# Lo parts on VectorE, another order of the drain, and unread products on TensorE

## The edit

`low` moves from GpSimd's list to VectorE's, at four points of a turn, and GpSimd signals the zeroed padding to TensorE by a semaphore of its own. The plan puts a whole scatter into gap B of a turn below 16, leaves gathers out of gaps C and D of turns 16 to 18, and opens the steps of the segment scattered in gap D of turn 17 at place 20 in place of 14 (place 8 of turn 18 in place of 2). ScalarE and VectorE get three small swaps. TensorE gets `keep_busy`: 64 products, whose results nothing reads, ahead of the first step of the last segment, and 3 behind each expert step from turn 17 on; at turn 17 it waits for the last relu of layer 3.

```diff
-                scatter_room = (4, 18, 4, 0)[gap] if t < NG else 26
+                scatter_room = (0, 26, 0, 0)[gap] if t < NG else 26
...
-                            open_from[s.no] = t * PLACES + (6 if t < NG + 3 else 12, 12, 12, 14)[gap]
+                            open_from[s.no] = t * PLACES + (6 if t < NG + 3 else 12, 12, 12, 20 if t == NG + 1 else 14)[gap]
...
                 if t >= NG and (gap == 1 or t >= NG + 3):
                     scatter()
                     gather()
-                elif t >= NG or gap == 0:
+                elif gap == 0:
                     gather()
                     scatter()
                 else:
                     scatter()
...
+            def low(k, i, free, count):
+
+                dve.wait_ge(norm_hi_ready[k], i + 1)
+                wait(dve, free, count)
+                for w in range(COLS[k]):
+                    last = dve.tensor_tensor(halves(k, 1)[:, w], full_of(k)[:, w], halves(k, 0)[:, w], ALU.subtract)
+                last.then_inc(norm_lo_ready[k], 1)
...
             norm_gains(0, 0, None, 0)
+            low(0, 0, conv_done[1], 0)
...
                 for s in routed_at(t, False):
                     choose(s)
+                if on(t - 1):
+                    low(2, t - 1, conv_done[3], (t - 1) * 2)
...
+                if on(t):
+                    low(1, t, conv_done[2], t * 2)
                 if on(t - 2):
                     gates(t - 2)
...
+                if on(t - 1):
+                    norm_shift(3, t - 1)
                 if on(t - 2):
                     mask(t - 2, 2)
                     mask(t - 2, 3)
-                if on(t - 1):
-                    norm_shift(3, t - 1)
+                if on(t + 1):
+                    low(0, t + 1, conv_done[1], t * 3 + 3)
...
                     norm_gains(3, t - 1, norm_lo_ready[1], t + 1 if on(t) else NG)
+                bias_results(t, 11)
+                if on(t - 1):
+                    low(3, t - 1, result_turned, t - 1)
                 for s in routed_at(t, True):
                     assign(s)
-                bias_results(t, 11)
...
                 evict(t, 0)
+                if on(t - 2):
+                    turned(t - 2)
                 if on(t - 3):
                     exp_in_place("gexp", exponent_steps_made, (t - 3) * 2 + 2, factor_ready, scale=-1.0)
-                if on(t - 2):
-                    turned(t - 2)
+                evict(t, 1)
                 if on(t - 1):
                     scale_rows(2, t - 1)
-                evict(t, 1)
                 evict(t, 2)
...
+                if on(t - 1):
+                    high(3, t - 1, result_turned, t - 1)
                 evict(t, 11)
                 if on(t - 2):
                     values(t - 2)
-                if on(t - 1):
-                    high(3, t - 1, result_turned, t - 1)
...
-            low(0, 0, conv_done[1], 0)
-
...
             for t in range(TURNS):
-                if on(t - 1):
-                    low(2, t - 1, conv_done[3], (t - 1) * 2)
-                move_rows(t, 0)
-                if on(t):
-                    low(1, t, conv_done[2], t * 2)
-                move_rows(t, 1)
-                if on(t + 1):
-                    low(0, t + 1, conv_done[1], t * 3 + 3)
-                move_rows(t, 2)
-                if on(t - 1):
-                    low(3, t - 1, result_turned, t - 1)
-                move_rows(t, 3)
+                for gap_ in range(4):
+                    move_rows(t, gap_)
...
+                    pe.wait_ge(padding_zeroed, k)
...
+            def keep_busy(count):
+
+                for _ in range(count):
+                    pe.matmul(conv_bank[0][:, :], w_hi[1][:, 0:128], w_hi[1][:, 0:512], start=True, stop=True)
...
                     hidden, turned_, result = STEPS[step]
+                    if turned_ == SEGS[-1].slot0:
+                        keep_busy(64)
...
+                    if t > NG:
+                        keep_busy(3)
...
+                if t == NG + 1:
+                    pe.wait_ge(relu_done[3], 2 * NG)
```

More of the change, by code:

```diff
@@ L343, in build @@
         patterns_made = sem("patterns_made")
+        padding_zeroed = sem("padding_zeroed")
         conv_weights_hi_made = sem("conv_weights_hi_made")
@@ L1393, in _ @@
                 pool.memset(v[:, :, 0:2], 0.0)
[L1394 to L1401, removed]
+                pool.memset(v[:, :, 2 + J:JP], 0.0).then_inc(padding_zeroed, 1)
             pool.iota(e_minus[:, :], pattern=[[1, E]], base=-E, channel_multiplier=0, allow_small_or_imprecise_dtypes=True)
```

## What the kernel has to compute

```python
h = relu(conv2d(layernorm(x), conv1)); h = relu(conv2d(layernorm(h), conv2)); h = relu(conv2d(layernorm(h), conv3))
h = layernorm(res(h)) @ out_w + out_b
h = concatenate([h, txt], axis=1)                  # (128, 205, 64)
h = h + attn(_layernorm(h))                        # scan over 205 tokens
y = _layernorm(h)
topk_vals, topk_idx = top_k(y @ gate_w + gate_b, 2)
moe = sum(softmax(topk_vals) * expert_out[topk_idx])   # relu(y @ w1 + b1) @ w2 + b2
h = h + layernorm(y + moe) * gamma + beta
```

## The kernel as it stood

| what | before |
|---|---|
| time, median of 3 runs (lowest to highest) | 2137.47 us (2134.16 to 2140.08) |
| the profiled execution: its time, its span | 2137.29 us, 2135.4 us |
| PE / DVE / ACT / POOL busy | 1738.0 / 1426.3 / 1219.7 / 1117.4 us |
| PE busy in 1121 to 1174 us, granted clock | 49.32 of 53 us, 1.00 |
| PE busy in 1922 to 1975 us, granted clock | 31.04 of 53 us, 0.56 |
| PE busy in 2029 to 2082 us, granted clock | 22.29 of 53 us, 0.50 |
| `low` on GpSimd: act x128, res x32 | 153.9 us (mean 1229 ns), 36.5 us (mean 1159 ns) |
| GpSimd issue of scatters x416, gathers x390 | 488.9 us (mean 1175 ns), 397.6 us (mean 1019 ns) |

### One profiled run, no edit

How to read it: one execution, slowest core, us unless ns; L and a number is a source line. 1 busy time by engine, 2 the same in 40 slices (tenths; PEclk the granted TensorE clock), 3 DMA queues, 4 the chain that set the end, 5 groups by cost and what they waited for, 6 DMA issues and landing times. The chain is left out here.

```text
span 2135.4 us, 33167 instructions
## 1 busy us (share of the span) xinstructions
PE 1738.0 (81%) x9872; PEld 1023.4 (48%) x9872; DVE 1426.3 (67%) x3080; ACT 1219.7 (57%) x2741; POOL 1117.4 (52%) x1036
## 2 busy tenths in 40 slices
PE   4689899899989999999999999989998775835440
PEld 1234444455555555555555555545555454625330
DVE  3343677858687979697978787878877663714124
ACT  2345576667676767575757585857577544423120
POOL 3121111626756666575748474847485755362745
PEclk9899999999999999999999999999997866655555
DMA  4000010334444445454444454535354544634621
GB/s 163 15 18 18 1 46 16 86 94 126 130 121 128 133 115 143 122 139 119 131 126 132 114 142 108 158 96 159 104 143 109 157 134 140 185 107 126 171 73 48
DMA packets 308435, 234.59 MB, mean 110 GB/s; under 512 B 98272, under 2 KB 290656, under 8 KB 308128
## 3 DMA queue, kind: packets, MB, share of 16 engines
q1 hardware_dynamic: 259528, 191.34, 31.8%
q0 software_dynamic: 26624, 26.93, 5.3%
q10 hardware_dynamic: 22104, 14.21, 2.5%
HBM read 169.67 MB, written 62.66 MB: 109 GB/s over the span
## 5 line engine op out<-in xcount | busy, mean ns | idle before, releaser
L1514 PE MATMUL conv_bank<-act,w_hi 128*128 128x512 f16 x2400 | 738.3, 390 | 57.0 <-POOL act L1400 40.3
L1453 POOL DMA_INDIRECT xs_dram<-rows,slot x416 | 488.9, 1175 | 208.7 <-issue 161.6
L1470 POOL DMA_INDIRECT got<-es_dram,slot x390 | 397.6, 1019 | 178.6 <-issue 115.9
L1514 PE MATMUL conv_bank<-act,w_lo 128*128 128x512 f16 x1200 | 465.4, 388 | 0.0
L1514 PEld LDWEIGHTS conv_bank<-act,w_hi 128*128 128x128 f16 x2400 | 235.1, 100 | 356.5 <-issue 91.1
L1400 POOL TENSOR_TENSOR act<-full,act 128x512 f16<-128x512 f32 x128 | 153.9, 1229 | 459.1 <-ACT act L1117 458.6
L1514 PEld LDWEIGHTS conv_bank<-act,w_lo 128*128 128x128 f16 x1200 | 118.9, 99 | 152.4 <-issue 12.7
L1255 ACT ACTIVATE xT<-double 128x256 f32<-128x256 f32 x176 | 66.3, 377 | 214.3 <-PE double L1623 207.4
L1623 PE MATMUL double<-expert,hid 128*128 128x64 f32 x1168 | 170.2, 296 | 0.0
L1623 PEld LDWEIGHTS double<-expert,hid 128*128 128x128 f32 x1168 | 165.6, 219 | 2.3 <-issue 1.1
L1259 ACT ACTIVATE hid<-double,expert 128x128 f32<-128x128 f32 x584 | 165.6, 374 | 0.0
(11 more groups left out here) (260 smaller groups left out, 3331.8 us busy)
## 6 DMA issues: line engine op xcount, KB each, us to landing
expert<-in_experts SPq DMA_DIRECT2D x560, 128.5 KB
x_tile<-xs_dram SPq DMA_DIRECT2D x176, 128.0 KB
es_dram<-o_tile SPq DMA_DIRECT2D x176, 128.0 KB
x_room<-in_x SPq DMA_DIRECT2D x16, 768.0 KB, 4.7
stream<-tok_dram SPq DMA_DIRECT2D x16, 768.0 KB
tok_dram<-tm SPq DMA_DIRECT2D x13, 576.0 KB
xs_dram<-rows,slot POOLq DMA_INDIRECT x416
got<-es_dram,slot POOLq DMA_INDIRECT x390
```

Source lines behind the costliest of these rows:

```text
L1453: pool.indirect_dma_start(xs_dram[s.no % XR], bass.IndirectOffsetOnAxis(ap=slot[0:p, s.no % GR, m, col:col + 1], axis=0), rows[0:p, rows_a ...
L1470: pool.indirect_dma_start(got[BUFFER[c]][0:p, col - first, m, :], None, es_dram[s.no % ER][0:s.slots * QR], bass.IndirectOffsetOnAxis(ap=s ...
L1514: mm = pe.matmul(dst, wt[k][:, o:o + T], src[:, half, w_in, :, kh:kh + J], start=(n == 0), stop=(n == last_n))
```

## On the chip

The kernel now needs 6.3% less time.

| | before | after |
|---|---|---|
| time, median (lowest to highest), 4 runs each | 2138.16 us (2134.16 to 2140.08) | 2002.10 us (2000.46 to 2007.39) |
| profiled execution: span | 2135.4 us | 1999.5 us |

The ratio is 0.937 (95% interval 0.9348 to 0.9393): 136 us faster, where 41 us were forecast.

The account below looks back on a forecast made before the run. TensorE, 93 to 94% busy, bounds the body, and from about 1655 us a chain sets the end; 25 (drain) + 8 (clock) + 8 (lo parts) = 41 us gives 2096 us, range 2052 to 2131 in 8 cases of 10.

Parts of the forecast that it names:

- 8 us for the filling: Start of the run: lo parts leave GpSimd, whose wait cost TensorE 40.3 us, for VectorE; 8 us gained.
- The body gains nothing: Body of the run: TensorE is busy 93 to 94%, only its waits count; the lo parts' move gains nothing there.
- 160 lo parts give VectorE 105 us more: VectorE's fixed order: about 0.65 us per lo part; 3.5 us delay per turn through 14 turns loses 49 us.
- the way to slower that the forecast named: VectorE's added lo parts delay scores and denominators: 49 us lost, drain gives 25 back, 2161 us; slower had chance 0.10.
- The drain's order gives 25 us: Drain: gathers behind the second-last segment's scatter, its steps opened behind the last group's logits; 25 us, the largest gain.
- some 30 us for the logits: Drain: without TensorE's 33.18 us stand for a token tile, the last group's logits come some 30 us sooner.
- the 5 us taken off behind them: Drain: the last scatter follows the logits' some 30 us, less GpSimd's time for postponed gathers, leaving 25 us.
- The unread products lift the clock and give back 8 us at the end: Last segment: clock rises from 0.50, step pitch falls from 4.04 to about 3 us; nine steps give some 8 us.
- about 1655: Time in us behind the last convolution, from which a chain from attention to the closing sets the end.

## Review

### Why the forecast had the side right and the size wrong

The kernel became 136 us faster (2138.2 to 2002.1 us), 41 us were forecast, and the time lies below the range given (2052 to 2131 us). The main cause of the outcome is the body, not the drain: 85 us were gained by turn 15 (its turned result came at 1520 us before, at 1435 us after), some 70 of them in the body and 15 in the filling of the pipe, and the forecast had 8 us for the filling and nothing for the body. Put into the kernel before by itself, the move of the lo parts (with the swaps on VectorE and the early hi part that go with it) gave 46 us and the two ScalarE swaps 37 us; of these, 43 and 40 us were there by turn 15, so that together they account for 83 of the 85. Taken out of the changed kernel, the drain's plan was worth 42 us and the unread products 2 us, which is within the uncertainty. That is 127 of the 136 us. The rest was not isolated, nor was the plan's whole scatter in gap B of the turns below 16.

- "The body gains nothing": this is the step that failed. It was argued from TensorE's busy share, 93 to 94%, with the remark that only what makes it wait counts there; but the waits were given no price, and the busy time was itself too long. TensorE's granted clock was 0.95 over eight turns of the body, that is, it stood at the lower of its two levels (1.2 and 2.4 GHz) for about 11 us of each turn (0.05 / 0.5 of 110.8 us), in a body with short waits in every turn: 2.5 us for VectorE's normaliser and, behind place 1, 1.7 us ahead of an expert step and 1.3 us for ScalarE's copy of the turned result. In the changed kernel, where the first two are gone and the third is 0.4 us, it stood at 1.00, the same products took 30.6 us less in eight turns, and the waits and other idle time were 23.4 us less: 54 us. The waits stood in the trace of before, 19.9 us for the normaliser and 13.2 us ahead of the expert step in these turns.
- The two parts of that gain work differently. With the lo parts moved alone, TensorE's busy time in the eight turns fell by 7 us and its idle time by 17 us, and the clock was 0.96; with the ScalarE swaps alone, busy time fell by 21 us and idle time by 5 us, and the clock was 0.99. So most of the lost clock belongs to the pair of waits behind place 1 (1.1 and 1.7 us in one turn, with 1.6 us of work between them), and the 2.5 us for the normaliser cost mainly themselves.
- "160 lo parts give VectorE 105 us more": each cost 0.683 us, so about 109 us, as estimated. What was missed is that GpSimd's subtraction held VectorE up while it ran. Beside three of them an addition over 16 columns took 3.58 us in place of 0.17, once in each of the eight turns. With the lo parts moved and nothing else but what goes with them, VectorE's busy time in eight turns fell from 720.07 to 700.71 us in spite of 54.6 us of new work: 0.92 us of hold for each. The reverse shows it as well: ten subtractions per turn given back to GpSimd, on weights, with a result that nobody reads, cost the changed kernel 92 us, and TensorE waited up to 5.0 us a turn for the normaliser again. So the way to slower that the forecast named had the wrong sign.
- The ScalarE swaps were not weighed in the forecast, which put them at nothing. They are two exchanges of lines: the copy of the turned result ahead of an exponential, and the eviction of place 1 ahead of eight scalings (3.2 us). With them alone TensorE's two waits behind place 1 went from the list and the kernel took 2099.6 us.
- "The drain's order gives 25 us": the mechanism was right, the term too small. The 33.18 us wait for a token tile ahead of the last group's tokens went, and from turn 17's result to the last logits the time fell from 194 to 166 us. With the old order and opening put back the wait was 29.49 us again, the logits came 35 us later (1831.86 against 1796.48 us) and the kernel was 42 us slower. So the some 30 us for the logits were about right; the 5 us taken off behind them, for the postponed gathers, were wrong, since 6 us more were gained there than the logits' 35. Part of that is a wait: GpSimd's gathers of the second-last segment stood 7.53 us for VectorE in the changed kernel, and 19.82 us with the opening alone put back. (The last convolution product began at 1679.4 us before, and not at about 1655 as the forecast has it; no term rests on this.)
- "The unread products lift the clock and give back 8 us at the end": they lifted it, from 0.51 to 0.68 behind the last logits, and the steps' pitch fell from 4.05 to 2.69 us where they ran at the higher level, as forecast. The time did not move, 2003.9 against 2002.1 us, because the last gathers stand in GpSimd's line behind those of the segment before, and the product that they need had already ended 15 us before their turn came. The gain lay off the path that sets the end.

On the hold, the Trainium skill (SBUF — State Buffer, "SBUF: two separate sides") says that VectorE and GpSimd share one pair of ports as an exclusive lock, which a VectorE operation takes in a 2-port mode or when it has two SBUF inputs, the latter only against a GpSimd operation that reads SBUF. The traces agree where they can be asked: a two-input addition took 3.58 us beside three subtractions, and at most 0.241 us in the changed kernel, where GpSimd does no subtraction. A one-input operation was held too (over 13 columns, median 0.935 us before, 0.175 us after); whether it ran in a 2-port mode no run shows.

### What to carry to other kernels

An engine that looks 93% busy may be busy too long: compare the granted clock of the body with 1.00, look where in a turn it falls, and price the waits just ahead of that place with what the clock gives back, not by their own length (here 21 us of busy time for 5 us of idle time). A wait behind which the clock hardly falls is worth about its length. Before work is left on GpSimd because it has room beside VectorE, look in the timeline for tiny VectorE operations that last as long as GpSimd's; moving the work can shorten both lists. And before a stage is sped up, ask which queue ends last behind it: here it was the line of indirect DMAs, and a clock a third higher bought nothing.

### What the runs showed of the hardware

- A GpSimd `tensor_tensor` of 128x512 lengthened VectorE's list by nearly its own duration: 0.92 us each in the mean of eight turns, beside a duration of 1.09 us (the median of the act lo parts).
- Three subtractions that follow each other without a pause (3.19 us) held one VectorE addition through all three, 3.58 us. Where each waits for the one before, VectorE's operations got in between and were some 0.8 to 1 us longer each.
- The hold goes both ways: the seven unread subtractions that stood together took 11.37 / 7 = 1.62 us each, where the median of all 157 was 1.173 us and the longest 3.900 us.
- The granted clock reacted to recurring waits of 1 to 2 us in a body with TensorE 93% busy: behind waits of 1.11 and 1.67 us it was 0.50 from 753 to 759.5 us. With the ScalarE swaps alone it was 0.99 in the body although a 2.5 us wait per turn was left; with the lo parts moved alone 0.96.
